# Token loads already transposed, the first layer norm folded into Wq, and scores and outputs spread over four quarters of TensorE

## The chip, the cores and the metric

The kernel runs on one core of a Trainium2 chip. The metric is device time in microseconds of one execution; lower is better. TensorE does matrix products (PE in the profile, PEld for its weight loads), VectorE is DVE, ScalarE is ACT, GpSimd is POOL, and SyncE (SP) issues most transfers. Each engine works through its own list in order; semaphores join the lists.

## The reference

A gated cross-attention block and a mixture of experts, on 64 sequences of 64 tokens with 128 features (4096 tokens, 32 tiles of 128 tokens, two sequences to a tile):

```python
q = (layernorm(x) @ Wq.T); k = ctx @ Wk.T; v = ctx @ Wv.T        # 16 heads of 64
q = layernorm(q, qn_w, qn_b); k = layernorm(k, kn_w, kn_b)       # per head
attn = softmax(q @ k.T / 8)                                      # 64 x 64 per head and sequence
x = x + tanh(g_xattn) * ((attn @ v) @ Wu.T + bu)
x = x + tanh(g_ffn) * moe(layernorm(x))                          # 8 experts, 2 per token, and a shared one
```

All values are float32. The means over each head are taken out of Wq and Wk beforehand, so that of the norm of q and k only the division by the root is left.

## The kernel before

The attention is a software pipeline written out by hand: `steps` calls `step(s)` for s from -3 to 33 on every engine, and in one step each engine works on several tiles. Step s normalises the tokens of tile s+3, transposes those of s+2, projects q, k and v of s+1, makes scores and softmax of s, the attention outputs of s-1 and the output projection of s-2. Nothing but the order in `step` and the semaphores decides what comes when.

TensorE's list in step s: two transposes of tokens (x and context, L914 and L915, into bank 6), the output projection of s-2 (L922, bank 7), the first half of the Q transposes (L893, bank 6), half of the Q projection, the second half of the Q transposes (L893, bank 7, waits for `y_read`, the reading of the output projection's bank), the other half of the Q projection, the K transposes, the K projection, then in turn four probability transposes (L956), the scores of one sequence (L972, 16 products of 64x64, each kept as two records), four more transposes, the scores of the other sequence; half of the V projection into bank 4 (waits for `sub_ready`, since the scores were there), the outputs of both sequences (L985), the other half of the V projection into bank 5. A projection is three products of 512 columns (L876 to L878), with high and low parts of both operands.

Each head's products use 64 of the 128 rows and 64 of the 128 columns of the array, a quarter. Before, the scores of a head pair alternate between two opposite quarters, the outputs of one sequence between two quarters in the same rows.

VectorE: low part of the tokens (`xc_lo`, L580), scaling of K (L664), reading of the output projection into `y_tmp` (L588), statistics of the next tokens, addition of `y_tmp` to the residual `x_res` (L605), its statistics, the normalised tokens `xn` (L618), sums of squares (L630), maximum and subtraction for each sequence (L639, L643), scaling of Q, sum and reciprocal of the softmax (L652, L656).

ScalarE: high part of the tokens (L352), copies of the transposed Q and K (L358), squares (L366), copies of the transposed probabilities (L372), the first output copy (L382), the exponential over both sequences (L389), the second output copy (L382), V copies (L396). In steps 1 and 2 it also issues the expert weights' transfers.

GpSimd: root of the tokens' variance (L497, L499), for Q and K `var_eps` (L508) and the power -0.5 (L510), root for the second norm (L489, L491), probabilities times reciprocal (L517), low parts of the expert weights (L522).

SyncE loads each tile of the context on its own, in a loop that waits for the transposes of the tile two before.

Of the kernel before, what the change touches and what calls it, by code (L numbers as in the profile page):

```python
# [23 lines left out]
GT = 4  # L24
GROUPS = TILES // GT
# [12 lines left out]
def flamingo_block(nc, x, ctx, g_xattn, g_ffn, wqT, wkT, wvT, wuT, bu, qn_w, qn_b, kn_w, kn_b,  # L38
                   wg, w1, b1, w2, b2, ws1, bs1, ws2, bs2, out):
    x_v = x.rearrange("b s d -> (b s) d").rearrange("(t p) d -> p t d", p=P)  # L40
    ctx_v = ctx.rearrange("b s d -> (b s) d").rearrange("(t p) d -> p t d", p=P)
    out_v = out.rearrange("b s d -> (b s) d").rearrange("(t p) d -> p t d", p=P)

    with ExitStack() as stack:
# [11 lines left out]
        c_in = sb("c_in", [P, 2, D])  # L56
        xn = sb("xn", [P, D])
# [11 lines left out]
        var_eps = sb("var_eps", [P, 2, HEADS])  # L69
        qk_n = wide[:, 2:4, :]  # L70
# [9 lines left out]
        y_tmp = sb("y_tmp", [P, D])  # L80
# [9 lines left out]
        mv = sb("mv", [P, 2])  # L90
        xv_eps = sb("xv_eps", [P, 1])
        x_rstd = sb("x_rstd", [P, 1])
# [15 lines left out]
        for name, width in (("lg", GT * E), ("gm", GT), ("gs", GT), ("gtop", GT * 8), ("gidf", GT * 2), ("gw", GT * 2),  # L108
# [14 lines left out]
        gT = sb("gT", [P, 2, GN], F32R)  # L123
# [3 lines left out]
        mv_tile = sb("mv_tile", [P, 2])  # L127
# [33 lines left out]
        xs_hi = sb("xs_hi", [P, 2, RT], F32R)  # L161
        xs_lo = sb("xs_lo", [P, 2, RT], F32R)
        xs_ix = sb("xs_ix", [P, 4, SUB], I32)
        w1_now = sb("w1_now", [P, 2, 2, FF], F32R)
# [16 lines left out]
        bn_done, mv_ready, xve_ready, xrs_ready, xn_ready = (sem(n) for n in ("bn_done", "mv_ready", "xve_ready", "xrs_ready", "xn_ready"))  # L181
        xt_done, xhi_ready, xlo_ready = sem("xt_done"), sem("xhi_ready"), sem("xlo_ready")
        proj_done, sq_ready, ss_ready, ve_ready, rstd_ready, qn_ready = (
            sem(n) for n in ("proj_done", "sq_ready", "ss_ready", "ve_ready", "rstd_ready", "qn_ready"))
# [5 lines left out]
        o_done, o_ready, y_done, y_read, x1_ready = (sem(n) for n in ("o_done", "o_ready", "y_done", "y_read", "x1_ready"))  # L190

        agg2_done = sem("agg2_done")
# [56 lines left out]

        def groups(eng, group):  # L250
# [22 lines left out]
        def _(sp):  # L273
            first = TILES // 8
            sp.dma_start(x_res[:, 0:first, :], x_v[:, 0:first, :]).then_inc(x_first, 16)
            for n, w in enumerate((wqT, wkT, wvT)):
                sp.dma_start(w_raw[:, n, :], w).then_inc(w_in[n], 16)
                if n < 2:
                    sp.dma_start(c_in[:, n, :], ctx_v[:, n, :]).then_inc(c_loaded[n], 16)

            for n, src in enumerate((g_xattn, g_ffn)):
                sp.dma_start(gates[:, n:n + 1], src.rearrange("(a n) -> a n", a=1).partition_broadcast(P).rearrange("p a n -> p (a n)")).then_inc(const_in, 16)
# [8 lines left out]
            with sp.Fori(0, TILES // 2 - 1) as i:  # L291
                for half in range(2):
                    sp.compute_val(2 * i + (half + 2))
                    wait_apart(sp, xt_done, 2 * i + (half + 1))
                    sp.dma_start(c_in[:, half, :], ctx_v[:, bass.ds(2 * i + (half + 2), 1), :].rearrange("p a d -> p (a d)")
                                 ).then_inc(c_loaded[half], 16)
# [33 lines left out]
        def _(sc):  # L330

            for n, (ready, count) in ((2, (w_in[2], 16)), (0, (w_centred, 1)), (1, (w_centred, 2))):
                sc.wait_ge(ready, count)
                nc.scalar.activation(w_hi[:, n, :], w_raw[:, n, :], ACT.Copy).then_inc(w_hi_ready, 1)
            def step(s, par, k):
                if k == 0:
                    sc.wait_ge(const_in, 12 * 16)
                    nc.scalar.activation(tg[:, :], gates[:, :], ACT.Tanh).then_inc(tanh_ready, 1)
# [10 lines left out]
                if has(k + 2):  # L349

                    sc.wait_ge(xt_done, s + 3)
# [766 lines left out]
```

## Time and profile before

| | |
|---|---|
| median of 3 runs | 772.2 us (771.98 to 772.94) |
| the profiled execution's own time | 772.79 us |
| its span, first to last instruction | 771.1 us |
| TensorE busy | 662.8 us, 86% |
| VectorE, ScalarE, GpSimd busy | 544.0, 434.3, 468.1 us |
| mean granted TensorE clock | 0.952 |

The attention fills the first 490 us or so of the span, the rest is routing and experts. A busy share says how full an engine's time is, not that the end depends on it. In the timeline a bracket behind an instruction gives the idle time before it and who ended it. In the chain of waits a piece begins where the one before it in the chain ends.

### The profile page before, as it was taken

What the parts mean: (1) busy time and instruction counts of PE and PEld (TensorE: products, weight loads), DVE (VectorE), ACT (ScalarE), POOL (GpSimd) and SP (SyncE); (2) the same over time, 40 slices, a digit from 0 to 9 for tenths busy, and PEclk for the clock granted to TensorE, in tenths of its full rate; (3) what the DMA queues carried; (4) which work ended last, traced back from release to release, by engine and by line L of the source; (5) the groups of instructions that cost most, each with busy time, mean ns of one, the idle gap of its engine ahead of it and who ended that gap; (6) DMA issues with size and microseconds to landing.
All of it is one profiled execution on the core that took longest, in us unless ns stands there. A gap on an engine that the chain in (4) does not pass through costs nothing.

```text
span 771.1 us, 20629 instructions
## 1 busy us (share of the span) xinstructions
PE 662.8 (86%) x7762; PEld 585.7 (76%) x7762; DVE 544.0 (71%) x1315; ACT 434.3 (56%) x835; POOL 468.1 (61%) x487
## 2 busy tenths in 40 slices
PE   0787999999999999999999998598882799999950
PEld 0665888888888888888888887488772799999950
DVE  5574878888888888888888876478886254444417
ACT  2454676666766667666676674165550345555525
POOL 3562776767777677777676864327777155555540
PEclk9998999999999999999999999789996799999995
DMA  6144000000000000000000000221116122222229
GB/s 202 40 139 116 8 6 6 7 7 9 5 6 9 6 9 5 6 8 6 9 6 5 2 2 2 43 46 56 48 56 106 52 76 77 74 79 75 73 77 292
DMA packets 43854, 35.75 MB, mean 46 GB/s; under 512 B 5376, under 2 KB 37904, under 8 KB 43760
## 3 DMA queue, kind: packets, MB, share of 16 engines
q1 hardware_dynamic: 34912, 19.33, 9.7%
q0 software_dynamic: 4720, 9.89, 4.2%
q10 hardware_dynamic: 4128, 5.25, 2.6%
q8 instruction: 62, 1.02, 0.6%
q14 instruction: 32, 0.26, 0.1%
HBM read 21.04 MB, written 13.42 MB: 45 GB/s over the span
## 4 chain that ended last, share of the span: by engine, by line
PE 70%; ACT 11%; DVE 8%; issue 3%; POOL 3%; DMA 2%; ACTq 1%; SPq 1%; DVEq 0%; POOLq 0%
PE ps L972 9%; PE ps L1076 9%; PE ps L922 8%; PE ps L893 7%; PE ps L876 5%; PE ps L878 5%; PE ps L877 5%; PE ps L985 5%; ACT spo L382 4%; PE ps L956 4%; ACT prob L389 4%; PE ps L1062 3%; PE ps L1063 2%; PE ps L1064 2%; PE ps L1023 2%
## 5 line engine op out<-in xcount | busy, mean ns | idle before, releaser
L510 POOL TENSOR_TENSOR rstd<-var_eps,expo 128x16 f32<-128x16 f32 x64 | 186.3, 2911 | 5.0
L358 ACT ACTIVATE qk_T<-ps,lnw 128x512 f32<-128x512 f32 x128 | 96.4, 784 | 59.3 <-PE ps L893 59.1
L553 POOL DMA_INDIRECT results<-spo,xs_ix x78 | 74.7, 957 | 75.5 <-DVE spo L856 63.3
L441 ACT ACTIVATE qk_T<-ps,b_cols 128x256 f32<-128x256 f32 x156 | 61.4, 475 | 64.5 <-PE ps L1064 64.5
L876 PE MATMUL ps<-w_hi,xc_hi 128*128 128x512 f32 x192 | 92.0, 479 | 1.2 <-DVE prob L643 1.2
L664 DVE TENSOR_TENSOR wide<-ps,rstd 128x512 f32<-128x512 f32 x128 | 84.6, 683 | 8.4 <-POOL rstd L510 8.4
L508 POOL TENSOR_TENSOR var_eps<-ss,eps 128x16 f32<-128x16 f32 x64 | 14.0, 219 | 117.5 <-DVE ss L630 117.5
L536 POOL DMA_INDIRECT routed<-w_raw,slot x64 | 62.5, 976 | 36.8 <-issue 18.0
L893 PE MATMUL ps<-ident,wide 128*128 128x128 f32 x512 | 74.2, 279 | 12.2 <-DVE xc_lo L580 11.4
L630 DVE TENSOR_REDUCE ss<-wide 128x16 f32<-128x1024 f32 x64 | 77.5, 1211 | 5.4 <-ACT wide L366 4.0
L893 PEld LDWEIGHTS ps<-ident,wide 128*128 128x128 f32 x512 | 62.6, 145 | 22.7 <-issue 9.6
L382 ACT ACTIVATE spo<-ps 128x512 f32<-128x512 f32 x64 | 37.9, 592 | 70.9 <-PE ps L985 70.9
L878 PE MATMUL ps<-w_hi,xc_lo 128*128 128x512 f32 x192 | 77.5, 404 | 0.0
L877 PE MATMUL ps<-w_lo,xc_hi 128*128 128x512 f32 x192 | 77.2, 402 | 0.0
L922 PE MATMUL ps<-wu_sb,spo 128*128 128x128 f32 x512 | 67.1, 286 | 10.7 <-ACT spo L382 10.7
L1076 PE MATMUL ps<-w_sb,qk_T 128*128 x624 | 75.9, 275 | 0.0
L922 PEld LDWEIGHTS ps<-wu_sb,spo 128*128 128x128 f32 x512 | 61.2, 196 | 18.4 <-ACT spo L382 17.8
L972 PE MATMUL ps<-qk_T 64*64 64x64 f32 x2048 | 73.3, 222 | 0.2 <-issue 0.2
L972 PEld LDWEIGHTS ps<-qk_T 64*64 64x64 f32 x2048 | 64.7, 135 | 11.0 <-issue 11.0
L1076 PEld LDWEIGHTS ps<-w_sb,qk_T 128*128 128x128 f32 x624 | 72.7, 192 | 0.0
L366 ACT ACTIVATE wide<-ps 128x512 f32<-128x512 f32 x128 | 70.1, 607 | 3.0 <-PE ps L878 2.9
L639 DVE TENSOR_REDUCE mx<-ps 128x8 f32<-128x512 f32 x64 | 44.2, 691 | 38.2 <-PE ps L972 38.2
(169 smaller groups left out, 1496.2 us busy)
## 6 DMA issues: line engine op xcount, KB each, us to landing
v_sb<-routed SPq DMA_DIRECT2D x39, 129.0 KB, 2.2
c_in<-in_ctx SPq DMA_DIRECT2D x32, 64.0 KB, 1.8
w_raw<-in_L_ffn_W ACTq DMA_DIRECT2D x1, 2048.0 KB, 8.5
wide<-results SPq DMA_DIRECT2D x8, 256.0 KB, 4.4
w_raw<-results SPq DMA_DIRECT2D x8, 256.0 KB, 4.9
out_x<-x_res SPq DMA_DIRECT2D x8, 256.0 KB, 4.3
results<-spo,xs_ix POOLq DMA_INDIRECT x78, 2.2
routed<-w_raw,slot POOLq DMA_INDIRECT x64, 2.3
```

The source lines that it names most:

```text
L358: nc.scalar.activation(qk_T[:, n, 4 * j:4 * j + 4, :].rearrange("p a n -> p (a n)"), ps[6 + j][:, :], ACT.Identity, bias=lnw[:, 2 * n + 1: ...
L510: nc.gpsimd.tensor_tensor(rstd[:, n, :], var_eps[:, n, :], expo[:, n, :], ALU.pow).then_inc(rstd_ready, 1)
L553: gp_.indirect_dma_start(out=results[:, :], out_offset=bass.IndirectOffsetOnAxis(ap=xs_ix[:, b4, a:a + 1], axis=0), in_=yb[:, b4, a, :], i ...
L630: nc.vector.tensor_reduce(ss[:, n, :], sq[:, n, :].rearrange("p (h d) -> p h d", h=HEADS), AX.X, ALU.add).then_inc(ss_ready, 1)
L664: nc.vector.tensor_tensor(qk_n[:, n, half * 512:(half + 1) * 512].rearrange("p (h d) -> p h d", h=8), ps[2 * n + half][:, :].rearrange("p ...
L876: nc.tensor.matmul(out_bank, xc_hi[:, par, src, :], w_hi[:, w, cols], start=True, stop=False)
L877: nc.tensor.matmul(out_bank, xc_hi[:, par, src, :], w_lo[:, w, cols], start=False, stop=False)
L878: return nc.tensor.matmul(out_bank, xc_lo[:, par, src, :], w_hi[:, w, cols], start=False, stop=True)
L893: last = nc.tensor.transpose(ps[6 + j][:, a * P:(a + 1) * P], qk_n[:, n, c0:c0 + P], ident[:, :])
L922: last = nc.tensor.matmul(ps[7][:, 0:D], o_T[:, p, :, :].rearrange("p b n -> p (b n)"), wu_sb[:, p, :], start=(p == 0), stop=(p == PAIRS - 1))
L972: last = nc.tensor.matmul(ps[4 + b][rows, p * S:(p + 1) * S], qk_T[rows, 0, p, b * S:(b + 1) * S], qk_T[rows, 1, p, b * S:(b + 1) * S], st ...
L1076: last_ = nc.tensor.matmul(ps[4 + n % 2][:, a * D:(a + 1) * D], hT[:, n % 2, c, a * P:(a + 1) * P], w2e[:, c, :], start=(c == 0), stop=(c ...
```

## The change

Token loads: the host gives x and the context a second time, feature by feature (`xT`, `ctxT`); SyncE loads both for four tiles at a time into `xc_in`, the first two such chunks without waiting. The token transposes on TensorE, the normalised tokens and the per-tile loads go. ScalarE and GpSimd split `xc_in` into high and low parts.

First layer norm: the tokens' mean is taken out by a product of Wq with a centring matrix at the start; the division by their root is not made, instead the epsilon of the norm of q is multiplied by the tokens' variance plus epsilon (`eps_q`), which gives the same q.

Root: the power -0.5 of GpSimd becomes logarithm and exponential on ScalarE and one Newton step on GpSimd.

Residual: tgbu is added to `x_res` by GpSimd ahead of time (`xp_ready`), and VectorE adds the output projection to it in one instruction.

Scores and outputs: both sequences and both row halves in turn, so that consecutive products lie in four different quarters; the scores have one increment of `s_done` and stand behind all probability transposes. The two scores banks now hold even and odd head pairs instead of the two sequences.

Gates are loaded and their tanh made first on ScalarE's queue. In the expert stage only places change: `gT`, `xs_hi`, `xs_lo` and `w1_now` now lie in the space of `w_hi` and `w_lo`.

```diff
@@ SyncE
+            def load_tokens(c):
+                for n, src in enumerate((xT, ctxT)):
+                    sp.dma_start(xc_in[:, c % 2, n, :], src[:, c * CK * P:(c + 1) * CK * P]).then_inc(c_loaded[c % 2], 16)
             for n, w in enumerate((wqT, wkT, wvT)):
                 sp.dma_start(w_raw[:, n, :], w).then_inc(w_in[n], 16)
-                if n < 2:
-                    sp.dma_start(c_in[:, n, :], ctx_v[:, n, :]).then_inc(c_loaded[n], 16)
+                if n == 1:
+                    load_tokens(0)
...
+            for c in range(1, TILES // CK):
+                if c >= 2:
+                    sp.wait_ge(xlo_ready, CK * (c - 1))
+                load_tokens(c)
@@ ScalarE
                 if has(k + 2):
-                    sc.wait_ge(xt_done, s + 3)
-                    nc.scalar.activation(xc_hi[:, par, :, :].rearrange("p a n -> p (a n)"), ps[6][:, 0:256], ACT.Copy).then_inc(xhi_ready, 1)
+                    tokens, loaded = token_columns(s + 2)
+                    sc.wait_ge(c_loaded[(s + 2) // CK % 2], loaded)
+                    if has(k):
+                        sc.wait_ge(v_done, 2 * s + 2)
+                    nc.scalar.activation(xc_hi[:, par, :, :], tokens, ACT.Copy).then_inc(xhi_ready, 1)
...
+                def inverse_root(n):
+                    sc.wait_ge(ss_ready, 2 * s + 3 + n)
...
+                    nc.scalar.activation(ln_var[:, n, :], ss[:, n, :], ACT.Ln, bias=eps_of(n, s + 1)).then_inc(ln_done, 1)
+                    sc.wait_ge(ln_done, 2 * s + 3 + n)
...
+                    nc.scalar.activation(root[:, n, :], ln_var[:, n, :], ACT.Exp, scale=-0.5).then_inc(root_ready, 1)
+                if has(k + 1):
+                    inverse_root(0)
                 if has(k - 1):
...
                     attention_output(1)
                 if has(k + 1):
+                    inverse_root(1)
@@ GpSimd
+                if has(k + 2):
+                    gp_.wait_ge(xhi_ready, s + 3)
+                    nc.gpsimd.tensor_tensor(xc_lo[:, par, :, :], token_columns(s + 2)[0], xc_hi[:, par, :, :].bitcast(F32),
+                                            ALU.subtract).then_inc(xlo_ready, 1)
...
-                        nc.gpsimd.tensor_tensor(rstd[:, n, :], var_eps[:, n, :], expo[:, n, :], ALU.pow).then_inc(rstd_ready, 1)
+                        gp_.wait_ge(root_ready, 2 * s + (3 + n))
+                        nc.gpsimd.tensor_tensor(newton[:, n, :], root[:, n, :], root[:, n, :], ALU.mult).then_inc(nw_step, 1)
+                        gp_.wait_ge(nw_step, done + 2)
+                        nc.gpsimd.tensor_tensor(newton[:, n, :], newton[:, n, :], var_eps[:, n, :], ALU.mult).then_inc(nw_step, 1)
+                        gp_.wait_ge(nw_step, done + 3)
+                        nc.gpsimd.tensor_scalar(newton[:, n, :], newton[:, n, :], -0.5, 1.5, ALU.mult, ALU.add).then_inc(nw_step, 1)
+                        gp_.wait_ge(nw_step, done + 4)
+                        nc.gpsimd.tensor_tensor(rstd[:, n, :], root[:, n, :], newton[:, n, :], ALU.mult).then_inc(rstd_ready, 1)
                 if has(k - 2):
                     rstd2(s - 2)
                 if has(k):
                     gp_.wait_ge(rinv_ready, s + 1)
...
+                if has(k - 1):
+                    gp_.wait_ge(tgbu_ready, 1)
+                    gp_.wait_ge(bn_done, s)
+                    nc.gpsimd.tensor_tensor(x_res[:, s - 1, :], x_res[:, s - 1, :], tgbu[:, :], ALU.add).then_inc(xp_ready, 1)
@@ VectorE
                     ve.wait_ge(y_done, s - 1)
-                    nc.vector.scalar_tensor_tensor(y_tmp[:, :], ps[7][:, 0:D], tg[:, 0:1], tgbu[:, :], ALU.mult, ALU.add).then_inc(y_read, 1)
+                    ve.wait_ge(xp_ready, s - 1)
+                    nc.vector.scalar_tensor_tensor(x_res[:, s - 2, :], ps[7][:, 0:D], tg[:, 0:1], x_res[:, s - 2, :], ALU.mult, ALU.add).then_inc(y_read, 1)
...
                     for j in range(2):
-                        ve.wait_ge(s_done, 2 * s + (j + 1))
+                        ve.wait_ge(s_done, s + 1)
@@ TensorE
+            for j in range(2):
+                nc.tensor.matmul(ps[j][:, :], centre[:, :], w_raw[:, 0, j * 512:(j + 1) * 512], start=True, stop=True).then_inc(wc_done, 1)
...
-                        elif j == 0 and has(k + 2):
-                            pe.wait_ge(xlo_ready, s + 3)
...
                 for b in range(2):
                     if has(k - 1):
                         transpose_probabilities(b)
-                    if has(k):
-                        for p in range(PAIRS):
-                            for h in range(2):
...
-                        last.then_inc(s_done, 1)
+                if has(k):
+                    wait_apart(pe, kT_ready, 2 * s + 2)
+                    wait_apart(pe, v_ready, 2 * s + 2)
+                    for a in range(PAIRS // 2):
+                        for b in range(2):
+                            for j in range(2):
+                                for h in range(2):
+                                    rows = slice(h * HD, (h + 1) * HD)
+                                    outs = slice((h ^ j) * HD, ((h ^ j) + 1) * HD)
...
+                    last.then_inc(s_done, 1)
                 if has(k + 1):
                     project_v(0)
...
+                if has(k - 1):
+                    wait_apart(pe, pt_ready, 2 * s)
+                    for p in range(PAIRS):
+                        at = p % 2 * (PAIRS // 2) + p // 2
+                        for h in range(2):
+                            for b in range(2):
...
+                                if p == PAIRS - 1 and h == 1:
+                                    last.then_inc(o_done, 1)
                 if has(k + 1):
                     project_v(1)
```

## Rows read from the trace of the kernel before

**Rows 1.** The page: busy us of each engine, and granted clock in 40 slices.
```profile
PE 662.8 (86%) x7762; PEld 585.7 (76%) x7762; DVE 544.0 (71%) x1315; ACT 434.3 (56%) x835; POOL 468.1 (61%) x487
...
PE   0787999999999999999999998598882799999950
...
PEclk9998999999999999999999999789996799999995
```

**Rows 2.** Busy us by stretch (from:to, length, busy and count of each engine).
```profile
173.00:300.00 127.00, 124.67 (x1743) 106.05 (x1739) 107.30 (x193) 86.62 (x156) 91.71 (x92) 1.00 0.03 7
```

**Rows 3.** The chain of waits over one step: start us, us, what.
```profile
256.61 0.60 ACT spo L382
257.20 0.95 ACT prob L389
258.15 0.49 ACT spo L382
258.65 0.04 issue
258.69 2.05 PE ps L922 x16
...
265.28 0.44 PE ps L956 x4
...
272.56 2.05 PE ps L922 x16
```

**Rows 4.** Timeline of a step, TensorE and VectorE: start us, us, engine, line.
```profile
251.25 0.60 PE L956 MATMUL ps<-ident,prob 128*128 128x128 f32 x4
251.78 1.15 PE L972 MATMUL ps<-qk_T 64*64 64x64 f32 x32
...
252.97 0.69 DVE L639 TENSOR_REDUCE mx<-ps 128x8 f32<-128x512 f32 x1 [0.89 <-PE ps L972]
...
253.77 0.69 DVE L643 TENSOR_TENSOR prob<-ps,mx 128x512 f32<-128x512 f32 x1
...
254.52 0.50 PE L876 MATMUL ps<-w_hi,xc_hi 128*128 128x512 f32 x1
...
255.41 1.91 PE L985 MATMUL ps<-spo,v_sb 64*64 64x64 f32 x64
...
261.71 0.60 PE L893 MATMUL ps<-ident,wide 128*128 128x128 f32 x4
...
265.11 0.60 PE L956 MATMUL ps<-ident,prob 128*128 128x128 f32 x4
```

**Rows 5.** The same timeline, GpSimd and what reads the output projection.
```profile
257.26 0.22 POOL L508 TENSOR_TENSOR var_eps<-ss,eps 128x16 f32<-128x16 f32 x1 [1.90 <-DVE ss L630]
257.56 2.92 POOL L510 TENSOR_TENSOR rstd<-var_eps,expo 128x16 f32<-128x16 f32 x1
...
260.44 0.18 POOL L489 TENSOR_TENSOR ve<-mv,eps 128x1 f32<-128x1 f32 x1
...
261.11 0.34 DVE L588 SCALAR_TENSOR_TENSOR y_tmp<-ps,tg,tgbu 128x128 f32<-128x128 f32 x1
...
261.22 1.91 POOL L517 TENSOR_TENSOR prob<-prob,rinv 128x1024 f32<-128x1024 f32 x1
...
263.08 0.58 POOL L522 TENSOR_TENSOR w_lo<-w_raw,w_hi 128x160 fp32r<-128x160 f32 x1
```

**Rows 6.** TensorE inside the outputs: records active in two short stretches.
```profile
255.90:255.99 0.09, 0.09 (x11) 1.00 0.00 0
256.26:256.35 0.09, 0.09 (x18) 1.00 0.00 0
```

**Rows 7.** Timeline of the start, TensorE and ScalarE.
```profile
26.63 0.20 ACT L338 ACTIVATE tg<-gates 128x2 f32<-128x2 f32 x1
...
29.11 0.63 PE L893 MATMUL ps<-ident,wide 128*128 128x128 f32 x4 [2.79 <-DVE xc_lo L580]
...
42.38 1.09 PE L893 MATMUL ps<-ident,wide 128*128 128x128 f32 x4 [2.93 <-DVE xc_lo L580]
...
55.77 2.02 PE L922 MATMUL ps<-wu_sb,spo 128*128 128x128 f32 x16 [0.35 <-ACT spo L382]
...
62.51 0.38 ACT L352 ACTIVATE xc_hi<-ps 128x256 fp32r<-128x256 f32 x1 [5.91 <-issue]
```

**Rows 8.** The old tail: one timeline row, and its stretch with granted clock.
```profile
478.63 3.64 PE L922 MATMUL ps<-wu_sb,spo 128*128 128x128 f32 x16 [1.49 <-ACT spo L382]
```
```profile
478.60:482.00 3.40, 3.37 (x16) 3.40 (x16) 0.91 (x2) 0.00 (x0) 1.90 (x1) 0.50 0.00 0
```

More of the change, by code:

```diff
@@ L24 @@
 GT = 4
+CK = 4
 GROUPS = TILES // GT
@@ L69, in flamingo_block @@
         var_eps = sb("var_eps", [P, 2, HEADS])
+        ln_var = sb("ln_var", [P, 2, HEADS])
+        root = sb("root", [P, 2, HEADS])
+        newton = sb("newton", [P, 2, HEADS])
         qk_n = wide[:, 2:4, :]
@@ L330, in _ @@
         def _(sc):
-            for n, (ready, count) in ((2, (w_in[2], 16)), (0, (w_centred, 1)), (1, (w_centred, 2))):
+            for n, src in enumerate((g_xattn, g_ffn)):
+                sc.dma_start(gates[:, n:n + 1], src.rearrange("(a n) -> a n", a=1).partition_broadcast(P).rearrange("p a n -> p (a n)")).then_inc(gates_in, 16)
+            sc.wait_ge(gates_in, 32)
+            nc.scalar.activation(tg[:, :], gates[:, :], ACT.Tanh).then_inc(tanh_ready, 1)
+            sc.preload_act_table_set("natural_log_exp_and_others")
+            for n, (ready, count) in ((2, (w_in[2], 16)), (0, (w_centred, 2)), (1, (w_centred, 3))):
                 sc.wait_ge(ready, count)
@@ L873, in _ @@
             pe.wait_ge(ident_ready, 1)
+            pe.wait_ge(centre_ready, 1)
+            pe.wait_ge(w_in[0], 16)
+            for j in range(2):
+                nc.tensor.matmul(ps[j][:, :], centre[:, :], w_raw[:, 0, j * 512:(j + 1) * 512], start=True, stop=True).then_inc(wc_done, 1)
             def project(out_bank, par, src, w, cols):
@@ L963, in step @@
                         transpose_probabilities(b)
[L964 to L974 removed]
+                if has(k):
[3 more added lines that the diff above has]
+                        for b in range(2):
+                            for j in range(2):
+                                for h in range(2):
+                                    rows = slice(h * HD, (h + 1) * HD)
+                                    outs = slice((h ^ j) * HD, ((h ^ j) + 1) * HD)
+                                    last = nc.tensor.matmul(ps[4 + j][outs, (2 * a + b) * S:(2 * a + b + 1) * S],
+                                                            qk_T[rows, 0, 2 * a + j, b * S:(b + 1) * S],
+                                                            qk_T[rows, 1, 2 * a + j, b * S:(b + 1) * S], start=True, stop=True)
+                    last.then_inc(s_done, 1)
@@ L975, in step @@
                 if has(k + 1):
                     project_v(0)
-                for b in range(2):
-                    if has(k - 1):
-                        if b == 0:
-                            wait_apart(pe, pt_ready, 2 * s)
-                        rows = slice(b * S, (b + 1) * S)
-                        for p in range(PAIRS):
-                            for h in range(2):
+                if has(k - 1):
[4 more added lines that the diff above has]
+                            for b in range(2):
+                                rows = slice(b * S, (b + 1) * S)
+                                q = (h ^ (p % 2)) * S
@@ L985, in step @@
                                 last = nc.tensor.matmul(ps[6 + b][h * HD:(h + 1) * HD, p * S:(p + 1) * S],
                                                         v_sb[rows, 1 - par, (2 * p + h) * HD:(2 * p + h + 1) * HD],
-                                                        prob_T[rows, p, h * S:(h + 1) * S], start=True, stop=True)
-                        last.then_inc(o_done, 1)
+                                                        prob_T[rows, at, q:q + S], start=True, stop=True)
+                                if p == PAIRS - 1 and h == 1:
+                                    last.then_inc(o_done, 1)
@@ L1104 @@
     arrays, args = {}, []
-    for name in _INS:
+    for k, name in enumerate(_INS):
         a = np.asarray(inputs[name])
+        if k in _BY_FEATURE:
+            a = a.reshape(TOKENS, D).T
         if name in _TRANSPOSED:
```

152 lines of the change are left out of this document (66 added, 86 removed).

## The prediction

> **What bounds the kernel now.** I read the page's busy shares and slices first. TensorE is busy in nearly all of every slice from the fourth to the twenty-fourth, at full granted clock in almost all of them [rows 1], and in a long steady stretch it is busy 124.67 of 127 us [rows 2]. That reads as "bound by TensorE", so I looked at the chain of waits, which shows what a shorter TensorE list could be worth. One attention step repeats every 272.56 - 258.69 = 13.87 us, and the chain leaves TensorE once per step: from the first output copy on ScalarE (256.61) over the exponential to the second output copy and the output projection (L922, 258.69) [rows 3]. TensorE hides most of these 2.08 us behind other work. So the step is balanced: TensorE has work all the time, and a second chain over ScalarE is about as long. Then I read one step in the timeline for the order on each engine [rows 4, 5], because a change that shortens TensorE's work shows its gain only where the other engines' results are ready earlier too.
>
> **Scores and outputs in four quarters.** Before, 32 records (16 products of 64x64) run in 16 pairs: L972 starts at 251.78, and VectorE's maximum L639 can start at 252.97, 1.19 us later [rows 4]. Whether four quarters overlap can be seen where the first batch of outputs ends and the second, in the other rows of the array, begins: in 0.09 us 18 records are active, against 11 in as long a stretch with one pair at a time [rows 6]. So four run nearly at the rate of two each, and I take 64 records in the time of 32: both batches of scores together 1.19 us to the maximum, both batches of outputs 1.20 us to the output copy (255.41 to 256.61, [rows 3, 4]). The other bound is no overlap: 32 records more per block, at the pace of 255.41's 64 in 1.91 us [rows 4], some 0.9 us more each. TensorE is spared about 0.9 us of scores, as much of outputs, a changeover, and two token transposes: some 2.2 us a step.
>
> What does it buy? The new order makes one increment for all scores and puts both probability transposes ahead of them. From the first of those transposes:
> - L956 to L972 was 251.78 - 251.25 = 0.53; four more transposes at 0.11 (0.44 in the chain, [rows 3]) give 0.97.
> - scores to maximum 1.19.
> - L639 to the end of L643, 252.97 to 254.46, and 0.06 to L876: 1.55. The V projection writes the bank that the scores were in, so it must wait for this subtraction. Before, the second batch of scores filled this time; now nothing does. TensorE stands for some 1.6 us.
> - L876 to L985 0.89, outputs to first output copy 1.20, then 2.08 to L922.
>
> The sum is 0.97 + 1.19 + 1.55 + 0.89 + 1.20 + 2.08 = 7.88 us, against 258.69 - 251.25 = 7.44 before [rows 3, 4]. ScalarE's order (output copy, exponential, output copy) stays, and both output increments now come together, so the 2.08 us lie bare but for one V projection (0.7). **Cost 0.44 us a step, although TensorE has less to do.**
>
> **The residual moves to GpSimd.** From L922 to the next L956 TensorE took 265.11 - 258.69 = 6.42 us without a wait [rows 3, 4]. In it the second half of the Q transposes (261.71, 3.02 us after L922) waits for y_read, because it uses the bank of the output projection. After the change y_read comes from an instruction that adds into x_res, and that waits for xp_ready: GpSimd's addition of tgbu in the step before, queued behind the product of the probabilities (L517), which is behind the second Newton chain and rstd2. Followed from L922's start:
> - ScalarE: logarithm and exponential over 16 columns come behind the second output copy; small activations take 0.20 [rows 7], and the second waits for the first: the root stands at about +0.35.
> - GpSimd: three dependent operations, 0.30 from start to start as L508 to L510, and a fourth of 0.22 [rows 5]: +1.55. The slow power (2.92 us, L510) is gone, a gain of about 1.7 us for rstd, but K's rstd was no wait of TensorE's.
> - rstd2: 261.22 - 260.44 = 0.78: +2.3. L517 to its successor 1.86: +4.15 [rows 5].
> - the new addition, 128x128: L522 does 160 columns in 0.58 [rows 5], so about 0.47: +4.62. (Its bounds: 0.2, a small operation's time, and 0.9.)
> - L588's successor 0.34 and two handovers of 0.05: +5.05.
>
> The transposes therefore start at +5.05 instead of +3.02: **2.0 us a step, a new wait** that is in series with the first loop. Before, L588 wrote a buffer of its own and needed nothing of GpSimd, and it started 2.4 us after L922 although L517 began only then [rows 5]. What is behind the wait on VectorE (scale of K, statistics, sums of squares) moves with it, and TensorE's K transposes come later than that anyhow.
>
> **The rest of a step.** xc_lo moves to GpSimd (256 columns, 0.6 to 0.9 us by L522) and is needed a whole step later; VectorE loses some 1.7 us (xc_lo, the normalised tokens, the addition, the copy), ScalarE gains four small activations (0.9 us) in places where it waited for TensorE; these hide behind the two waits and cost nothing. The first root pair sits ahead of the probability copies, which have 1.5 us to spare before L985.
>
> Step: 13.87 + 0.44 + 2.0 = 16.3 us. Some 29 steps: 29 x 2.4 = +70; the last two steps have no projections and I take 2 less.
>
> **Start and end.** The first Q transposes waited for VectorE's xc_lo, 2.79 us before 29.11 and 2.93 before 42.38 [rows 7]; the token transposes and this wait go, and two powers of 2.9 us leave the first chain. The centring product (two of 512 columns in full precision, 1.7 to 2.0 us each at half clock, estimated from L922's 2.05 us for 8 products of 128 columns at full clock, [rows 3]) and a larger token transfer ahead of Wv give back 1 to 2. I count 4 us earlier at the first L922 (55.77). ScalarE's stand behind its own weight transfers (5.91 us before 62.51, [rows 7]) stays, but K's transposes no longer wait for xc_lo behind it: 1 more. Bounds 2 and 9. The end of attention saves 1 us (no separate addition and copy before normalising). The expert stage is untouched but for where its tiles lie.
>
> Sum, on the profiled execution's own 772.79 us (0.6 above the median): 772.8 + 70 - 2 - 5 - 1 = 834.8, **about 835 us**.
>
> **Rivals.**
> - *Quarters don't overlap in a long run* (15%): the 0.09 us of [rows 6] could be instructions fetched ahead. At 0.9 us more in each of two blocks the step is 18.1: +52, **887 us**. Against it: 7 records more are active at once as soon as two batches overlap. The Trainium skill, TensorE: Matmul & The Clock Gate ("Wait — 56ns, not 53.3ns?"), states that the time from one product's start to the next never drops below about 25 ns; by that page 64 records would take 1.6 us and the kernel, by an estimate from it, about 874 us. The trace doesn't agree where products lie in different quarters [rows 6].
> - *The clock falls* (13%): TensorE now stands 1.6, 1.5 and 2.0 us in each step. In the old tail a stand of 1.49 us before L922 was followed by the lower of the two levels (granted 0.50, that is 1.2 GHz), and this L922 took 3.64 instead of 2.05 us [rows 3, 8]. Against it: in the slices of the expert stage in which TensorE is 0.8 to 0.9 busy, most keep full clock [rows 1]. One such loss per step is +1.6 x 29: **881 us**; several are more.
> - *The residual's wait is hidden* (9%): GpSimd's chain is 2 us shorter than I count. Then only the 0.44 remains: 772.8 + 13 - 6 = **780 us**.
> - *Faster* (8%): TensorE's work, not the chain, sets the step, as its 98% says. Then 2.2 us less a step, of which the old wait of 0.3 is no part: 29 x 2.2 + 6 off, **703 us**. It decides only if the three new waits together stay below 2.4 us a step; I count 5. What speaks for it is [rows 2] alone; what speaks against it is that each wait is for a result that cannot come earlier.
> - *The early loads bring nothing* stays inside the forecast's range.
>
> **Numbers.** The forecast has 52%, with 820 to 850 as its own range (step 15.9 to 16.8, start 2 to 9). Below lie 17%, above 28% in the two slow rivals and 3% beyond them. A range of 815 to 890 leaves out the low rivals and little above. Slower by over 0.2% (what a measurement of this kernel can tell): 0.90, same 0.02, faster 0.08.
>
> **What the changed profile would show.** Period of L922's successor 16.3 us. TensorE idle before the second Q transposes for the addition into x_res, some 2.0; before the first V projection for the subtraction, 1.6; before the output projection for ScalarE, 1.4. Scores: 64 records in about 1.1 us, outputs too; if 1.9, the first rival. GpSimd's new addition ends 4.6 us after the output projection starts. First output projection near 51.7. Granted clock 1.00 through the steady stretch; if not, the second rival. The prediction is wrong if VectorE's addition into x_res doesn't wait, or the period is under 15.5.

## The result, and the profile after

The changed kernel takes **863.8 us** (median of 9 runs, 861.7 to 867.0) against 772.1 us for the kernel before (10 runs, 770.6 to 775.5): ratio 1.1185, 95% interval 1.1163 to 1.1207. It is slower. The forecast was 835 us in a range of 815 to 890; the sign and the range held, the point was 29 us too low.

The page of the changed kernel: busy us of each engine, TensorE's and its granted clock's slices.

```profile
PE 619.9 (72%) x7702; PEld 533.6 (62%) x7702; DVE 493.2 (57%) x1189; ACT 464.0 (54%) x964; POOL 362.2 (42%) x712
...
PE   2767776777777767676777676766988189999960
...
PEclk9988999999999999999999999997999789999995
```

Every engine but ScalarE does less than before [rows 1], and TensorE's digits fell from 9 to 7 and 6. By stretch (from:to, length, busy and count of PE, PEld, DVE, ACT, POOL, then granted clock):

```profile
173.00:300.00 127.00, 90.98 (x1449) 73.64 (x1447) 75.33 (x126) 76.42 (x157) 48.54 (x125) 0.97 0.03 10
```

TensorE is busy 91 of 127 us where it was 124.67 [rows 2]. What it waits for stands in one step of the timeline (start us, us, engine, line, in brackets the idle time before and its releaser):

```profile
300.93 2.02 PE L958 MATMUL ps<-wu_sb,spo 128*128 128x128 f32 x16 [1.33 <-ACT spo L408]
301.02 0.21 ACT L390 ACTIVATE root<-ln_var 128x16 f32<-128x16 f32 x1
...
301.31 0.22 POOL L545 TENSOR_TENSOR newton<-root 128x16 f32<-128x16 f32 x1 [1.83 <-ACT root L390]
...
302.20 0.22 POOL L551 TENSOR_TENSOR rstd<-root,newton 128x16 f32<-128x16 f32 x1
...
303.19 1.90 POOL L558 TENSOR_TENSOR prob<-prob,rinv 128x1024 f32<-128x1024 f32 x1
...
305.05 0.45 POOL L563 TENSOR_TENSOR x_res<-x_res,tgbu 128x128 f32<-128x128 f32 x1
...
305.61 0.35 DVE L636 SCALAR_TENSOR_TENSOR x_res<-ps,tg,x_res 128x128 f32<-128x128 f32 x1 [2.45 <-POOL x_res L563]
...
306.01 0.66 PE L939 MATMUL ps<-ident,wide 128*128 128x128 f32 x4 [1.92 <-DVE x_res L636]
...
310.43 1.16 PE L1009 MATMUL ps<-qk_T 64*64 64x64 f32 x64
...
311.66 0.69 DVE L680 TENSOR_REDUCE mx<-ps 128x8 f32<-128x512 f32 x1 [1.95 <-PE ps L1009]
...
313.20 0.50 PE L922 MATMUL ps<-w_hi,xc_hi 128*128 128x512 f32 x1 [1.61 <-DVE prob L684]
...
314.10 1.16 PE L1023 MATMUL ps<-spo,v_sb 64*64 64x64 f32 x64
...
315.31 0.60 ACT L408 ACTIVATE spo<-ps 128x512 f32<-128x512 f32 x1 [2.90 <-PE ps L1023]
...
317.48 0.68 PE L958 MATMUL ps<-wu_sb,spo 128*128 128x128 f32 x4 [1.33 <-ACT spo L408]
```

(L958 is now the output projection, L939 the transposes of Q and K, L922 to L924 a projection, L1009 the scores, L1023 the outputs.) The reader is to see three stands of TensorE: 1.33 us for ScalarE's second output copy, 1.92 us for VectorE's addition into `x_res`, which itself waits for GpSimd's, and 1.61 us for the first subtraction. They are the three that were forecast. The step is 317.48 - 300.93 = 16.55 us; 16.3 was forecast.

Not forecast for the likeliest case was this: one step in three or so takes 18.15 to 18.19 us, 10 of the 28 between the output projections of tile 1 and tile 29 in the profiled execution. Timeline and two stretches of the next step:

```profile
322.56 1.01 PE L939 MATMUL ps<-ident,wide 128*128 128x128 f32 x4 [1.92 <-DVE x_res L636]
323.23 0.78 PE L922 MATMUL ps<-w_hi,xc_hi 128*128 128x512 f32 x1
...
324.65 1.76 PE L939 MATMUL ps<-ident,wide 128*128 128x128 f32 x8
```
```profile
305.90:309.30 3.40, 3.29 (x21) 2.90 (x22) 2.22 (x7) 2.59 (x5) 0.96 (x3) 1.00 0.01 2
322.70:326.10 3.40, 3.40 (x14) 3.01 (x14) 1.74 (x6) 2.21 (x4) 0.88 (x2) 0.50 0.16 43
```

In the second stretch the granted clock is 0.50, the lower of the two levels (1.2 GHz), right after TensorE stood 1.92 us; in the same place of the step before it was 1.00. Such a stretch of 3.4 us costs about 1.6 us. All ten of these stretches begin 5.2 to 6.1 us after the start of the step's L958, that is within about 1 us of the end of this stand (5.08 us).

**The difference, by the forecast's terms.** The two profiled spans differ by 862.5 - 771.1 = 91.4 us. Output projections of tiles 1, 29 and 31 start here:

```profile
77.66 1.58 PE L958 MATMUL ps<-wu_sb,spo 128*128 128x128 f32 x12 [1.31 <-ACT spo L408]
...
557.28 0.91 PE L958 MATMUL ps<-wu_sb,spo 128*128 128x128 f32 x6 [1.33 <-ACT spo L408]
...
580.25 2.02 PE L958 MATMUL ps<-wu_sb,spo 128*128 128x128 f32 x16 [1.27 <-ACT spo L408]
```

Before they stood at 78.10, 466.82 and 487.40.

| | measured | forecast |
|---|---|---|
| up to tile 1 | 77.66 - 78.10 = -0.4 | -5 |
| 28 steps, length | 28 x (16.555 - 13.883) = +74.8 | +70 (29 x 2.4) |
| 28 steps, lower clock | 10 x 1.61 = +16.1 | 0 (a rival) |
| last two steps | 22.97 - 20.58 = +2.4 | -2 |
| rest | 282.25 - 283.7 = -1.4 | -1 |
| sum | +91.5 | +62 |

The forecast counted 29 steps. The 29th, from tile 29 to tile 30, lies here in the row of the last two steps.

### The profile page after: what moved, and what is told of

It reads as the page before. It is cut to its first block, busy times and chain, and to the rows that moved or that the text cites. A ratio compares the mean times of both kernels' runs of the same rounds, so it can differ in the third digit from the quotient of the medians.

```text
span 862.5 us, 20660 instructions
## 1 busy us (share of the span) xinstructions
PE 619.9 (72%) x7702; PEld 533.6 (62%) x7702; DVE 493.2 (57%) x1189; ACT 464.0 (54%) x964; POOL 362.2 (42%) x712
## 4 chain that ended last, share of the span: by engine, by line
PE 52%; POOL 15%; DVE 13%; ACT 11%; issue 5%; DMA 2%; ACTq 1%; DVEq 0%; SPq 0%; POOLq 0%
PE ps L1115 8%; PE ps L939 7%; POOL prob L558 6%; PE ps L922 5%; PE ps L1009 4%; PE ps L1023 4%; PE ps L924 4%; PE ps L923 4%; ACT prob L415 4%; PE ps L992 3%; ACT spo L408 3%; DVE mx L680 3%; DVE prob L684 3%; PE ps L1101 3%; PE ps L1103 2%
## 5 line engine op out<-in xcount | busy, mean ns | idle before, releaser
L922 PE MATMUL ps<-w_hi,xc_hi 128*128 128x512 f32 x192 | 96.2, 501 | 60.6 <-DVE prob L684 50.2
L939 PE MATMUL ps<-ident,wide 128*128 128x128 f32 x512 | 85.8, 308 | 64.3 <-DVE x_res L636 57.5
L939 PEld LDWEIGHTS ps<-ident,wide 128*128 128x128 f32 x512 | 68.6, 159 | 85.2 <-DVE x_res L636 70.3
L958 PE MATMUL ps<-wu_sb,spo 128*128 128x128 f32 x512 | 66.4, 284 | 44.8 <-ACT spo L408 44.8
L958 PEld LDWEIGHTS ps<-wu_sb,spo 128*128 128x128 f32 x512 | 61.1, 196 | 57.2 <-ACT spo L408 57.2
L922 PEld LDWEIGHTS ps<-w_hi,xc_hi 128*128 128x128 f32 x192 | 39.6, 206 | 70.7 <-DVE prob L684 54.9
L924 PE MATMUL ps<-w_hi,xc_lo 128*128 128x512 f32 x192 | 80.3, 418 | 0.0
L923 PE MATMUL ps<-w_lo,xc_hi 128*128 128x512 f32 x192 | 79.6, 415 | 0.0
L379 ACT ACTIVATE wide<-ps 128x512 f32<-128x512 f32 x128 | 72.0, 603 | 8.6 <-PE ps L924 7.3
L558 POOL TENSOR_TENSOR prob<-prob,rinv 128x1024 f32<-128x1024 f32 x32 | 60.8, 1901 | 9.4 <-DVE rinv L697 9.4
L636 DVE SCALAR_TENSOR_TENSOR x_res<-ps,tg,x_res 128x128 f32<-128x128 f32 x32 | 11.2, 351 | 81.6 <-POOL x_res L563 72.9
L545 POOL TENSOR_TENSOR newton<-root 128x16 f32<-128x16 f32 x64 | 13.8, 215 | 101.9 <-ACT root L390 101.9
```

Source lines behind the costliest of these rows:

```text
L379: nc.scalar.activation(sq[:, n, j * 512:j * 512 + 512], ps[2 * n + j][:, :], ACT.Square, scale=HD ** -0.5).then_inc(sq_ready, 1)
L558: nc.gpsimd.tensor_tensor(pv, pv, rinv[:, :].unsqueeze(2).to_broadcast([P, 2 * PAIRS, S]), ALU.mult).then_inc(p_ready, 1)
L922: nc.tensor.matmul(out_bank, xc_hi[:, par, src, :], w_hi[:, w, cols], start=True, stop=False)
L923: nc.tensor.matmul(out_bank, xc_hi[:, par, src, :], w_lo[:, w, cols], start=False, stop=False)
L924: return nc.tensor.matmul(out_bank, xc_lo[:, par, src, :], w_hi[:, w, cols], start=False, stop=True)
L939: last = nc.tensor.transpose(ps[6 + j][:, a * P:(a + 1) * P], qk_n[:, n, c0:c0 + P], ident[:, :])
```

## The experiments

Kernels of one group ran on one chip beside the kernel before. The step is read from the starts of the output projection in the profile of each.

**1. The residual's addition earlier.** In GpSimd's list the addition of tgbu moves ahead of the second Newton chain, rstd2 and the product of the probabilities:

```diff
+                if has(k - 1):
+                    gp_.wait_ge(tgbu_ready, 1)
+                    gp_.wait_ge(bn_done, s)
+                    nc.gpsimd.tensor_tensor(x_res[:, s - 1, :], x_res[:, s - 1, :], tgbu[:, :], ALU.add).then_inc(xp_ready, 1)
                 if has(k - 2):
                     rstd2(s - 2)
...
-                if has(k - 1):
-                    gp_.wait_ge(tgbu_ready, 1)
...
```

> The changed kernel with GpSimd's addition of tgbu into x_res moved ahead of rstd2 and of the product of the probabilities in its list. My theory: the wait of the second Q transposes for it (1.9 us a step) goes, a step falls from 16.55 to 14.5 us, and with one stand less the clock falls less often: 863.8 - 59 = 805 us with the clock's losses as they are, 789 without them. Rival (the stand only moves to the next late result, or the clock is the main cost): a step over 15.5 us, 835 us or more.

Measured 784.3 us, before 771.9, ratio 1.0168 (1.0136 to 1.0199); step 14.41 us, with no long step. The chain of waits no longer passes through GpSimd:

```profile
303.42 0.50 ACT spo L408
303.91 0.14 issue
304.05 2.02 PE ps L958 x16
306.07 0.44 PE ps L939 x4
306.51 0.23 PE ps L922
306.74 0.23 PE ps L923
306.96 0.23 PE ps L924
307.19 0.44 PE ps L939 x4
```

The second transposes follow the projection at once, 3.14 us after L958 starts instead of 5.08. On the page GpSimd's share of the chain falls from 15% to 2%. So one addition's place in GpSimd's list cost 2.14 us a step and, with it, the stretches at the lower clock of the 28 steps.

**2. Only the order of scores and outputs undone** (two batches by sequence, as before; the residual's wait stays):

```diff
-                if has(k):
-                    for a in range(PAIRS // 2):
-                        for b in range(2):
-                            for j in range(2):
...
+                    if has(k):
+                        wait_apart(pe, v_ready, 2 * s + (b + 1))
+                        for p in range(PAIRS):
+                            for h in range(2):
...
```

> The changed kernel with scores and outputs in the old order (one sequence after the other, two quarters at a time, two increments). My theory: the four quarters save TensorE work but make the step 0.5 us longer, since the first subtraction starts later; undoing them gives 16.0 us a step, 863.8 - 15 = 849 us, or a little less if the clock falls less often. Rival (TensorE's work counts in the step): undoing them costs 1.8 us a step, 905 us or more.

Measured 862.0 us, ratio 1.1157 (1.1119 to 1.1195). The undisturbed step is 16.05 us, as expected, 0.50 less than with four quarters. The time missed: now two steps of three are long ones of 17.7 us (19 of 28), so the lower clock took back what the order gave.

**3. Only the new order, in the kernel before** (its `y_tmp`, power, per-tile loads and token transposes stay):

> The kernel before with nothing but the new order of scores and outputs (and VectorE's reads of them). My theory: 13.87 + 0.5 us a step, 772 + 15 = 787 us, and up to 16 us more if the clock falls as in the changed kernel. Rival (TensorE's work sets the step): about 2 us a step less, 712 us.

Measured 789.1 us, before 771.9, ratio 1.0209 (1.0167 to 1.0252), step 14.35 us: +0.48 on 13.87, where 0.44 was worked out. TensorE is busy 607.3 instead of 662.8 us, and the kernel is slower by about 2%. With this the rival "faster, 703 us" falls: TensorE's work was not what set the step.

**4. The changed kernel with products in two quarters at a time.** Only the loops' nesting changes; waits and increments stay:

```diff
-                    for a in range(PAIRS // 2):
+                    for j in range(2):
                         for b in range(2):
-                            for j in range(2):
+                            for a in range(PAIRS // 2):
...
-                    for p in range(PAIRS):
-                        at = p % 2 * (PAIRS // 2) + p // 2
-                        for h in range(2):
-                            for b in range(2):
+                    for b in range(2):
+                        for p in range(PAIRS):
+                            at = p % 2 * (PAIRS // 2) + p // 2
+                            for h in range(2):
```

> The changed kernel with the same waits and increments, but with the loops over scores and outputs turned so that neighbouring products lie in two quarters only. My theory: 64 records take 0.9 us more in each block and both lie on the chain that sets the step: 18.3 us a step, 863.8 + 52 = 916 us. Rival (overlap of four brings nothing, or lies off the chain): 864 us.

Measured 886.2 us, ratio 1.1494 (1.1451 to 1.1538). Timeline of one step:

```profile
210.68 1.91 PE L1009 MATMUL ps<-qk_T 64*64 64x64 f32 x64
...
212.63 0.69 DVE L680 TENSOR_REDUCE mx<-ps 128x8 f32<-128x512 f32 x1 [2.68 <-PE ps L1009]
...
215.07 1.91 PE L1023 MATMUL ps<-spo,v_sb 64*64 64x64 f32 x64
...
216.27 0.60 ACT L408 ACTIVATE spo<-ps 128x512 f32<-128x512 f32 x1 [3.61 <-PE ps L1023]
```

Both blocks now take 1.91 instead of 1.16 us, so the four quarters do overlap in the changed kernel. But the undisturbed step is 17.26 us, +0.71, where I expected both blocks to count. Only the scores' did: the outputs of the first sequence now end halfway, and ScalarE starts its copy 1.20 us after the block's start, as it did with four quarters (315.31 - 314.10 = 1.21). My expectation of 18.3 us had overlooked that this edit moves the first increment of `o_done` forward. The undisturbed step can be read only where several stand in a row (three from 201.18): the clock fell more often here, the mean granted clock is 0.884 against 0.938 in the changed kernel.

**5. ScalarE's stand filled.** Ten transposes of the identity into a free bank, ahead of the wait for the output copy; nothing uses them:

```diff
+                    for a in range(10):
+                        nc.tensor.transpose(ps[6][:, a % 4 * P:(a % 4 + 1) * P], ident[:, :], ident[:, :])
                     pe.wait_ge(o_ready, 2 * s - 2)
```

> The changed kernel with ten transposes of the identity into bank 6 put ahead of the output projection's second wait, so that TensorE works 1.1 us of the 1.33 us in which it stood for ScalarE. They compute nothing that is used. My theory: every third or fourth step of 18.2 us is a fall of the granted clock that follows the stands; with one stand filled the falls are fewer or gone while the other steps stay at 16.55 us: 848 us if all go. Rival (the long steps have another cause, a transfer for instance; or transposes don't help): 864 us, with the same pattern of steps.

Measured 866.7 us, ratio 1.1199 (1.1177 to 1.1222), with 9 long steps of 18.2 us in the same 28. The filler did what it was to do: over the whole kernel TensorE stands 14.1 instead of 102.0 us for ScalarE before the output projection. The stretches at the lower clock begin 5.2 to 5.6 us after the output projection starts, behind the stand for the residual, as in the changed kernel. A miss: that stand is not the one that matters, or transposes don't help. These two are not told apart.

**6. Both causes undone together:** experiments 1 and 2 in one kernel.

> The changed kernel with both: GpSimd's addition to the residual early, and scores and outputs in the old order. What is left of the change: transposed loads, folded norm, root by logarithm and Newton step. My theory: the two causes add up, so a step is 14.41 - 0.5 = 13.9 us and the kernel takes 784 - 15 = 769 us, as before within 0.5%. Rival (a third cost in the rest of the change): 14.3 us a step, 780 us or more.

Measured 768.5 us, ratio 0.9929 (0.9909 to 0.9949); step 13.92 us, against 13.87 before, and none of its 28 is a long one. The two causes are the whole of the loss in the steady stretch, but for some 0.05 us a step; the early loads, the split of the low parts, the root and the folded norm together cost it nothing. The median is 5 us below that of the kernel before. The profiled execution, the slowest of the four (771.9 us), shows little of that: the output projection of tile 1 starts 3.0 us earlier (75.13 instead of 78.10), and at the end of the span 1.0 us of it is left.

**7. The tokens' low part ahead of eps_q** in GpSimd's list:

```diff
+                if has(k + 2):
+                    gp_.wait_ge(xhi_ready, s + 3)
+                    nc.gpsimd.tensor_tensor(xc_lo[:, par, :, :], token_columns(s + 2)[0], xc_hi[:, par, :, :].bitcast(F32),
+                                            ALU.subtract).then_inc(xlo_ready, 1)
                 if has(k + 3):
                     gp_.wait_ge(mv_ready, s + 4)
...
```

> The changed kernel with GpSimd's low part of the tokens ahead of the epsilon of the next tile in its list. My theory for the missing gain at the start: the first projection waits for xc_lo, which stands behind the epsilon, which waits for VectorE's statistics behind the weights' preparation. Then the first projection starts at 19.5 instead of 20.9 us, and the rest of the attention is earlier by about that. Rival (the weights' low part is what ends last): 20.5 us or later.

One run, 865.7 us, a span of 863.9. The first projection starts at 19.73 instead of 20.90, and the output projection of tile 1 at 75.87 instead of 77.66. The whole is no shorter in this one execution (the changed kernel took 861.7 to 867.0), so that the rest of the attention gains by it isn't shown; the steps are 16.57 and 18.18 us.

**8. The fastest version.** Experiments 1 and 7; on TensorE both V halves behind the outputs; on ScalarE both output copies ahead of the exponential; on VectorE the addition into `x_res` ahead of K's first scaling (only TensorE's and ScalarE's edits are shown):

```diff
@@ TensorE
-                if has(k + 1):
-                    project_v(0)
                 if has(k - 1):
                     wait_apart(pe, pt_ready, 2 * s)
...
                 if has(k + 1):
+                    project_v(0)
                     project_v(1)
@@ ScalarE
                     attention_output(0)
+                    attention_output(1)
...
-                if has(k - 1):
-                    attention_output(1)
```

> A version that should beat both: the addition to the residual early, the low part of the tokens first, the four-quarter outputs ahead of both halves of the V projection on TensorE, both output copies ahead of the exponential on ScalarE, and VectorE's reading of the output projection ahead of the scaling of K. My theory: TensorE's wait for the subtraction is then covered by the outputs, and the output projection no longer waits for the exponential: 12.7 to 13.1 us a step, 784 - 28 x 1.5 = 735 to 750 us. Rival (the exponential, now later, is late for the next step): 14 us a step or more, 770 us.

Measured 730.6 us (729.8 to 731.0), before 773.6, ratio 0.9444 (0.9426 to 0.9462); step 12.48 us; both lie somewhat below the expected range. One of the 28 steps takes 13.97 us (see experiment 10).

**9. The residual's stand filled.** Four more products of 512 columns ahead of the second half of the Q transposes, into a bank that the next projection overwrites:

```diff
                 if has(k):
+                    if has(k + 1) and has(k - 2):
+                        for a in range(4):
+                            nc.tensor.matmul(ps[1][:, :], xc_hi[:, 1 - par, 0, :], w_hi[:, 0, cols[1]], start=True, stop=True)
                     transpose_qk(0, qt_done, (1,))
```

> The changed kernel with four more products of 512 columns on TensorE in each step, in the stand before the second half of the Q transposes (1.92 us, for the addition into x_res). They write the bank of the second Q projection, which the real projection overwrites right after, so nothing is computed with them; at 0.43 us each they take 1.7 us and fit into the stand. Theory: this stand is what the clock falls hang on, since every kernel with it (the changed one, two batches, two quarters, ScalarE's stand filled) showed falls and every one without it showed none in the steady stretch. Then the falls go, all steps are 16.55 us and the median is 864 - 16 = 848 us. Rival: not the idle TensorE but the length of the step, or the other two stands, decide; then the long steps of 18.2 us stay and the median is 864 us, or more if the filler delays the transposes by a few hundredths of a microsecond a step.

Measured 847.6 us (845.9 to 849.4), before 772.5, ratio 1.0964 (1.0935 to 1.0992): **16 us less than the changed kernel, with more work on TensorE.** All 28 steps are 16.55 to 16.58 us. The mean granted clock is 0.954 to 0.960 in its four executions and 0.927 to 0.939 in those of the changed kernel, so this is more than one profile's luck. Its timeline, and the same stretch as above:

```profile
310.59 1.08 PE L974 MATMUL ps<-w_hi,xc_hi 128*128 128x512 f32 x4
...
312.68 0.66 PE L939 MATMUL ps<-ident,wide 128*128 128x128 f32 x4 [1.01 <-DVE x_res L636]
```
```profile
173.00:300.00 127.00, 97.03 (x1386) 78.73 (x1385) 77.08 (x132) 78.83 (x162) 52.89 (x132) 1.00 0.03 10
```

The granted clock is 1.00 where it was 0.97. The four products took 1.08 us, not the 1.7 that I had taken for them: TensorE still stands 1.01 us, and the transposes start as late as before. So the wait is unchanged and only TensorE's idleness in it is shorter; with that the long steps are gone. Products in another stand were not tried, nor transposes in this one.

**10. How much of experiment 8 is TensorE's order:** experiment 1 and both V halves behind the outputs, nothing else.

> The changed kernel with two edits: the addition of tgbu to x_res ahead of the second Newton chain (as in the run that brought 784 us and a step of 14.41 us), and on TensorE the outputs of both sequences ahead of both halves of the V projection, without ScalarE's, VectorE's and the low part's moves of the fastest kernel so far. Theory: the outputs no longer wait behind the V half that waits for the subtraction, so the chain from subtraction to outputs (0.89 us, and part of the 1.5 us stand) leaves the step, and both V halves cover ScalarE's 2.08 us: step 12.7 to 13.2 us, 737 to 750 us. Rival: most of the gain to 730.6 us came from ScalarE's order (both output copies ahead of the exponential); then the step stays at 13.5 us or more and the time at 760 us or more.

Measured 746.5 us (745.9 to 750.7), ratio 0.9665 (0.9646 to 0.9684), step 13.13 us, as expected. Against experiment 1 the outputs' place is worth 14.41 - 13.13 = 1.28 us a step; the other moves of experiment 8, not told apart, are worth 0.65 more. In nearly all of the 28 steps the outputs run in one piece; one breaks for 0.37 us, and one, of 14.32 us, has a longer stand of its own; here are the outputs of an ordinary step and then this one:

```profile
256.60 1.16 PE L1021 MATMUL ps<-spo,v_sb 64*64 64x64 f32 x64 [0.74 <-ACT spo L398]
```
```profile
322.40 1.11 PE L1021 MATMUL ps<-spo,v_sb 64*64 64x64 f32 x58 [0.73 <-ACT spo L398]
322.53 0.69 DVE L684 TENSOR_TENSOR prob<-ps,mx 128x512 f32<-128x512 f32 x1
...
323.85 0.69 DVE L684 TENSOR_TENSOR prob<-ps,mx 128x512 f32<-128x512 f32 x1
...
324.89 0.34 PE L1021 MATMUL ps<-spo,v_sb 64*64 64x64 f32 x6 [1.38 <-issue]
...
325.16 0.50 PE L922 MATMUL ps<-w_hi,xc_hi 128*128 128x512 f32 x1
...
325.27 0.60 ACT L408 ACTIVATE spo<-ps 128x512 f32<-128x512 f32 x1 [2.80 <-PE ps L1021]
```

The last three products of the outputs (6 records) wait for nothing in the program, yet stand 1.38 us here, together with the V projection behind them. Its first half needs only the first subtraction, which ended at 322.53 + 0.69 = 323.22, before the stand, so that wait doesn't explain it. Experiment 8 has such breaks too, in two of its 28 steps, of 0.33 and 1.67 us. The cause stays open.

## Why the prediction was right, and where it was not

The two causes and the sign were worked out ahead. That 863.8 us still lies within 815 to 890 is owed to the room that was left for the two slow rivals: the forecast's own range was 820 to 850 us, and more than half of what it missed is the lower clock, which its sum had at nothing.

- **The reading of the bound was right.** [Rows 2] say TensorE 98% busy, the chain says that it is balanced with ScalarE. Experiment 3 decides for the chain: with fewer TensorE microseconds the step grew by 0.48.
- **Order of scores and outputs, +0.44 a step: right.** Measured +0.48 (experiment 3), +0.50 (16.55 - 16.05, experiment 2) and +0.49 (14.41 - 13.92, experiments 1 and 6). From the first L992 (the probability transposes) at 309.46 to L958 at 317.48 it is 8.02 us in the timeline, 7.88 were counted.
- **Four quarters in the time of two: right.** 64 records in 1.16 us against 32 in 1.15 [rows 4]; 1.91 when only two are in turn (experiment 4). The rival of 887 us falls. The Trainium skill, TensorE: Matmul & The Clock Gate ("Wait — 56ns, not 53.3ns?"), has no product start sooner than about 25 ns after the last. Counted by records the trace doesn't agree, as 64 lie within 1.16 us, some 18 ns each; counted by products of two records it is 36 ns, which the rule allows. Which of the two the rule means no run here decides, but the 1.6 us a block that I drew from it did not come.
- **The residual's new wait, +2.0 a step: right,** term by term: the transposes start 306.01 - 300.93 = 5.08 us after L958, 5.05 were counted; the addition on GpSimd takes 0.45, 0.47 was estimated. Experiment 1 takes away 2.14.
- **The loop's sum** was thus 16.3 against 16.55 us, 7 us over 28 steps: 0.14 in the residual's wait (2.14 for 2.0), 0.05 in the order, and 0.05 that experiment 6 leaves. It finds both causes additive and no third one of any size.
- **The clock: the rival of 881 us came true in part.** It was held at 13% because TensorE at 0.8 to 0.9 busy kept full clock elsewhere [rows 1]. Those rows hold no stand like these three, so they spoke against it less than I let them. There was not one loss a step but one in three, at the 1.6 us that [rows 3, 8] gave: +16.1, more than half of the error. Of the three new stands, the falls here hang on the one before the second Q transposes: they begin within about 1 us behind it (experiments 2, 5 and 7 too), they go when it goes (experiment 1), and they go when products fill it (experiment 9). Ten transposes in ScalarE's stand did nothing (experiment 5). But it is not the only stand that a fall can follow. In experiment 4, 15 of the 20 stretches at the lower clock begin 13.6 to 16.7 us after the start of L958, behind the stand for the subtraction, and experiment 3, which has no residual's stand, has one fall in its 28 steps (at 120.2 us, behind a stand of 1.97 us for the subtraction; that step took 15.09 us). So what I wrote ahead of experiment 9, that every kernel without this stand showed none, does not hold. Why only one step in three or four is hit, and why two of three are in the shorter step of experiment 2, is not explained by any run.
- **The start, -4 and -1: mis-sized.** It measured -0.4 at tile 1; the first output projection came at 56.12, where 51.7 was forecast and 55.77 stood before. The timeline of the start shows what stood in the way:

```profile
12.20 2.34 POOL L535 TENSOR_TENSOR w_lo<-w_raw,w_hi 128x1024 fp32r<-128x1024 f32 x1 [6.37 <-ACT w_hi L345]
12.37 2.20 DVE L615 TENSOR_SCALAR w_mean<-w_mean 128x32 f32<-128x32 f32 x1
...
19.89 0.19 POOL L526 TENSOR_SCALAR eps_q<-mv 128x1 f32<-128x1 f32 x1 [5.35 <-DVE mv L651]
20.03 0.72 POOL L530 TENSOR_TENSOR xc_lo<-xc_in,xc_hi 128x256 fp32r<-128x256 f32 x1
...
20.90 0.76 PE L922 MATMUL ps<-w_hi,xc_hi 128*128 128x512 f32 x1 [10.43 <-POOL xc_lo L530]
```

The low part of the tokens stands behind `eps_q`, which waits for VectorE's statistics, which stand behind the preparation of the weights: the first projection came at 20.90, against 19.22 before. I had counted what was removed and not what the moved instruction queues behind. Experiment 7 gives back 1.17 us of it. The rest isn't settled: kernels that start with the same instructions reach the output projection of tile 1 at 77.66 (the changed kernel), 73.53 (experiment 1), 73.13 (2) and 77.02 (4), and the stretches at the lower clock lie in different places there (39.4 to 46.2 and 63.3 to 70.1 in the changed kernel; none around 40 in experiments 1 and 2).
- **The last two steps: the residual's wait again.** The first of them is the forecast's 29th, so +2.4 - 2 = +0.4 was forecast for both and +2.4 came. In the step from tile 29 to tile 30 the second Q transposes start 562.36 - 557.28 = 5.08 us after the output projection, and 469.54 - 466.82 = 2.72 before:

```profile
562.36 1.26 PE L939 MATMUL ps<-ident,wide 128*128 128x128 f32 x8 [2.61 <-DVE x_res L636]
```
```profile
469.54 1.33 PE L893 MATMUL ps<-ident,wide 128*128 128x128 f32 x8 [0.26 <-DVE y_tmp L588]
```

That is +2.36. The 2 us that I took off for the missing projections did not come.

## What to carry to other kernels

Before an addition is given to another engine, follow that engine's list: what stands ahead of the new instruction is part of the new wait, and here its place alone was worth 80 us (863.8 to 784.3). Fewer instructions on the busiest engine were worth nothing here, since the results that they wait for came no earlier; merge two batches only where other work can lie in the gap between them, and put that work behind the instruction whose result is waited for. Where a new stand opens on TensorE, look at the granted clock behind it, and price that apart from the wait.

## What the runs showed of the hardware that I had not expected

- Four more products of 512 columns, 1.08 us in an otherwise idle 1.92 us, made the kernel 16 us faster (863.8 to 847.6, with the kernel before at 772.1 and 772.5 us beside them); the granted clock no longer fell to 0.50 in the 28 steps.
- A 128x32 scaling on VectorE took 2.20 us beside a subtraction of 128x1024 on GpSimd, and ended with it (12.37 + 2.20 = 14.57, 12.20 + 2.34 = 14.54). The Trainium skill, GPSIMD Engine Reference (1. Specifications), has GpSimd share its SBUF interfaces with VectorE, with contention for VectorE's instructions in a two-port mode or with two SBUF inputs. The trace agrees with a contention; whether this scaling, with its one input, ran in such a mode no row shows, and no run here separated the two.
- The last three products of the outputs were held back 1.38 and 1.67 us in one step of 28 each (experiments 10, 8), though nothing in the program holds them; in an ordinary step all 64 records take 1.16 us.
